# Router sigmoid as silu(l)/l, the last sum of the attention on GpSimd, and another order of the stages

### Which function is being tuned?

```python
def ffn(x):                                   # x: layer norm of the stream
    logits = x @ W_gate_router                # 8 experts
    scores = sigmoid(logits)
    _, sel = top_k(scores + expert_bias, 2)
    w = take_along_axis(scores, sel)
    w = w / (w.sum(-1, keepdims=True) + 1e-20)
    shared = silu(x @ Wg_s) * (x @ Wu_s) @ Wd_s
    h = silu(x @ Wg[e]) * (x @ Wu[e])         # e: the two experts of each token
    return shared + sum_e(w[e] * (h @ Wd[e]))

x = x + 0.5 * ffn(layernorm(x))
x = x + attention(layernorm(x))               # feature map elu + 1, running sums of k*v over
                                              # 256 tokens; inside: layernorm(y) * gamma + beta
x = x + 0.5 * ffn(layernorm(x))
```

### Which lines change?

The exponential of the negative logit, the sum with 1 and the reciprocal give way to: the logit moved away from zero by 1e-15 (two VectorE operations), its silu on ScalarE, its reciprocal on VectorE, and the product of the two. The next transpose into that PSUM bank waits for the logit's second operation instead of for the exponential. `end_x2` moves from VectorE to GpSimd. The three plans and the places of the attention chunks have new numbers.

```diff
-            def in_exp(s):
-                act.wait_ge(logits_ready, s + 1)
-                need(act, w_made, s)
-                act.activation(exp_neg[:], ps_f[:, 0:TILES * E].rearrange("p (i e) -> p i e", e=E), ACT.Exp,
-                               scale=-1.0).then_inc(exp_made, 1)
+            def in_silu(s):
+                act.wait_ge(logit_read, 2 * s + 2)
+                need(act, sel_chain, SEL_LAST * (s - 1) + 1)
+                act.activation(logit_silu[:], logit[:], ACT.Silu).then_inc(logit_silu_made, 1)
...
+            def in_logit(s, k):
+                logits = ps_f[:, 0:TILES * E].rearrange("p (i e) -> p i e", e=E)
+                if k == 0:
+                    dve.wait_ge(logits_ready, s + 1)
+                    need(dve, logit_read, 2 * s)
+                    dve.tensor_scalar(away[:], logits, 0.0, 2.0 * OFF_ZERO, ALU.is_ge, ALU.mult
+                                      ).then_inc(logit_read, 1)
+                if k == 1:
+                    dve.wait_ge(logit_read, 2 * s + 1)
+                    need(dve, logit_silu_made, s)
+                    need(dve, logit_inverted, s)
+                    dve.scalar_tensor_tensor(out=logit[:], in0=away[:], scalar=-OFF_ZERO, in1=logits,
+                                             op0=ALU.add, op1=ALU.add).then_inc(logit_read, 1)
+                if k == 2:
+                    dve.wait_ge(logit_read, 2 * s + 2)
+                    need(dve, sel_chain, SEL_LAST * (s - 1) + 1)
+                    dve.reciprocal(logit_inv[:], logit[:]).then_inc(logit_inverted, 1)
...
             def in_sel(s, k):
                 if k == 0:
-                    dve.wait_ge(exp_made, s + 1)
-                    ins = dve.tensor_scalar(denom[:], exp_neg[:], 1.0, None, ALU.add)
-                if k == 1:
-                    ins = dve.reciprocal(score[:], denom[:])
+                    dve.wait_ge(logit_silu_made, s + 1)
+                    dve.wait_ge(logit_inverted, s + 1)
+                    ins = dve.tensor_tensor(score[:], logit_silu[:], logit_inv[:], ALU.mult)
...
-            def end_x2(c):      # VectorE
-                dve.wait_ge(z_scaled, c + 1)
-                dve.tensor_tensor(x2[c][:], z_gamma[:], x2[c][:], ALU.add).then_inc(x2_made, 1)
+            def end_x2(c):      # GpSimd
+                pool.wait_ge(z_scaled, c + 1)
+                pool.tensor_tensor(x2[c][:], z_gamma[:], x2[c][:], ALU.add).then_inc(x2_made, 1)
...
             def in_yT(s):
-                need(pe, exp_made, s)
+                need(pe, logit_read, 2 * s)
```

The part of the plans that holds ScalarE's functions with a table, a slot (silu, router) and an attention chunk (exponential), old and new; the attention's places are counted from the chunk's own place:

```diff
-    in_exp -2.76, silu 0.58 1.02 2.23 3.83 3.89 5.11 5.66         # slot, 7 places long
+    in_silu 1.44, silu 0.87 1.79 3.48 4.04 4.54 5.52 7.68
-    ("att_exp:0", 2.66), ("att_exp:1", 2.91),
+    ("att_exp:0", 4.47), ("att_exp:1", 4.80),
-ATT_STEP = [8.67, 19.01, 29.62, 43.61, 53.98, 64.58, 75.00, 85.59]
+ATT_STEP = [8.38, 18.82, 32.83, 43.37, 53.83, 64.37, 74.85, 85.40]
```

More of the change, by code:

```diff
@@ L22 @@
 TOP_FILL = 3.0e38
+OFF_ZERO = 1e-15
 SLOTS = [(1, 0), (1, 1), (1, 2), (1, 3), (2, 0), (1, 4), (2, 1), (1, 5),
@@ L30 @@
 SLOT_PLAN = [
-    ("in_stat", -6.34), ("in_aggr", -5.86), ("in_norm", -5.61), ("in_hi", -4.23), ("in_rstd", -4.19),
-    ("in_yT", -4.17), ("in_lo", -3.90), ("in_route", -2.91), ("in_exp", -2.76), ("in_sel:0", -1.64),
[9 rows of a table removed]
+    ("in_rstd", -11.24), ("in_stat", -6.78), ("in_aggr", -6.62), ("in_lo", -3.93), ("in_yT", -3.82),
+    ("in_norm", -3.21), ("in_route", -2.76), ("in_logit:0", -2.21), ("in_hi", -1.84), ("up:0", -1.07),
[9 rows of a table added]
 ]
 FIRST_PLAN = [
-    ("in_rstd", -37.48), ("in_stat", -33.68), ("in_aggr", -32.41), ("start_route", -28.78),
-    ("in_norm", -27.48), ("in_yT", -18.75), ("start_consts", -16.61), ("in_route", -15.43),
[11 rows of a table removed]
+    ("in_stat", -144.87), ("in_norm", -130.59), ("in_aggr", -127.91), ("start_route", -108.04),
+    ("in_yT", -105.35), ("in_route", -102.21), ("start_ffn:0", -98.76), ("in_lo", -93.85), ("up:0", -90.32),
[12 rows of a table added]
 ]
 ATT_PLAN = [
-    ("att_stat", 0.13), ("att_aggr", 0.28), ("att_norm", 1.13), ("att_rstd", 1.49), ("att_lo", 1.54),
[8 rows of a table removed]
-    ("end_oT", 11.31), ("end_res", 11.43), ("end_stat", 11.51), ("end_aggr", 11.52), ("end_proj", 11.77),
-    ("end_rstd", 12.14), ("end_x2", 12.79), ("end_norm", 13.00), ("end_zg", 13.30),
+    ("att_rstd", -4.53), ("att_kv:0", -2.69), ("att_kv:1", -2.48), ("att_kv_lo:0", -2.04), ("att_kv:2", -1.87),
+    ("att_kv:3", -1.09), ("att_stat", -0.49), ("att_aggr", -0.16), ("att_mul:0", 0.54), ("att_kv_lo:1", 0.98),
+    ("att_lo", 1.31), ("att_yT", 1.94), ("att_qkv:0", 2.16), ("att_feat:0", 2.32), ("att_norm", 2.98),
[6 rows of a table added]
+    ("end_o_lo", 10.16), ("att_cum_copy:3", 10.57), ("end_res", 10.95), ("end_oT", 11.17), ("end_stat", 11.27),
+    ("end_aggr", 11.38), ("end_proj", 11.57), ("end_o_hi", 12.57), ("end_norm", 14.62),
 ]
-ATT_STEP = [8.67, 19.01, 29.62, 43.61, 53.98, 64.58, 75.00, 85.59]
+ATT_STEP = [8.38, 18.82, 32.83, 43.37, 53.83, 64.37, 74.85, 85.40]
 def broadcast_free(ap, axis, n):
@@ L179, in macaron_kernel @@
         fyT_lo = [sb(f"fyT_lo{i}", [P, CHUNK], F32R) for i in range(2)]
-        exp_neg, denom, score, biased, rest = (
-            sb(n, [P, TILES, E]) for n in ("exp_neg", "denom", "score", "biased", "rest"))
+        away, logit, logit_inv, logit_silu, score, biased, rest = (
+            sb(n, [P, TILES, E]) for n in ("away", "logit", "logit_inv", "logit_silu", "score", "biased", "rest"))
         top_val, top_two = sb("top_val", [P, TILES, 8]), sb("top_two", [P, TILES, 8])
@@ L225, in macaron_kernel @@
         fyT_ready, fyT_hi_made, fyT_lo_made = sem("fyT_ready"), sem("fyT_hi_made"), sem("fyT_lo_made")
-        logits_ready, exp_made, w_made, w_ready = (
-            sem("logits_ready"), sem("exp_made"), sem("w_made"), sem("w_ready"))
+        logits_ready, logit_read, logit_inverted, logit_silu_made, w_made, w_ready = (
+            sem("logits_ready"), sem("logit_read"), sem("logit_inverted"), sem("logit_silu_made"), sem("w_made"),
+            sem("w_ready"))
         sel_chain = sem("sel_chain")
@@ L240, in macaron_kernel @@
         z_ready, z_added, z_scaled, x2_made = sem("z_ready"), sem("z_added"), sem("z_scaled"), sem("x2_made")
-        SEL_LAST = 11
+        SEL_LAST = 10
         def by_rows(w):
@@ L364, in end_zg @@
                                    ).then_inc(z_scaled, 1)
+            def end_x2(c):
+                pool.wait_ge(z_scaled, c + 1)
+                pool.tensor_tensor(x2[c][:], z_gamma[:], x2[c][:], ALU.add).then_inc(x2_made, 1)
             walk({"in_rstd": in_rstd, "att_rstd": att_rstd, "end_rstd": end_rstd, "att_beta": att_beta,
-                  "att_kv": att_kv, "att_kv_lo": att_kv_lo, "att_mul": att_mul, "end_zg": end_zg})
+                  "att_kv": att_kv, "att_kv_lo": att_kv_lo, "att_mul": att_mul, "end_zg": end_zg, "end_x2": end_x2})
         @block.scalar
@@ L463, in _ @@
             walk({"start_route": start_route, "start_ffn": start_ffn, "start_att": start_att, "in_norm": in_norm,
-                  "att_norm": att_norm, "end_norm": end_norm, "in_hi": in_hi, "in_exp": in_exp, "silu": silu,
+                  "att_norm": att_norm, "end_norm": end_norm, "in_hi": in_hi, "in_silu": in_silu, "silu": silu,
                   "att_hi": att_hi, "att_exp": att_exp, "att_kv_hi": att_kv_hi, "att_cum_copy": att_cum_copy,
@@ L551, in in_sel @@
                 if k == 0:
-                    dve.wait_ge(exp_made, s + 1)
-                    ins = dve.tensor_scalar(denom[:], exp_neg[:], 1.0, None, ALU.add)
+                    dve.wait_ge(logit_silu_made, s + 1)
+                    dve.wait_ge(logit_inverted, s + 1)
+                    ins = dve.tensor_tensor(score[:], logit_silu[:], logit_inv[:], ALU.mult)
                 if k == 1:
-                    ins = dve.reciprocal(score[:], denom[:])
+                    ins = dve.tensor_tensor(biased[:], score[:], broadcast_free(ebias_b[:], 1, TILES), ALU.add)
                 if k == 2:
-                    ins = dve.tensor_tensor(biased[:], score[:], broadcast_free(ebias_b[:], 1, TILES), ALU.add)
-                if k == 3:
                     for i in range(TILES):
                         ins = dve.max(top_val[:, i, :], biased[:, i, :])
+                if k == 3:
+                    ins = dve.tensor_copy(top_two[:, :, 0:2], top_val[:, :, 0:2])
                 if k == 4:
-                    ins = dve.tensor_copy(top_two[:, :, 0:2], top_val[:, :, 0:2])
-                if k == 5:
                     need(dve, w_made, s)
@@ L567, in in_sel @@
                         ins = dve.match_replace(rest[:, i, :], top_two[:, i, :], biased[:, i, :], -TOP_FILL)
-                if k == 6:
+                if k == 5:
                     ins = dve.scalar_tensor_tensor(out=picked[:], in0=rest[:], scalar=-TOP_FILL, in1=score[:],
                                                    op0=ALU.is_equal, op1=ALU.mult)
```

(15 more changed lines are left out.)

### What does the profiler show before the change?

One profiled execution on the slowest core, in us unless ns is written; L12 is line 12 of the kernel. 1 busy time (PEld: TensorE's weight loads), 2 busy tenths in 40 slices (PEclk: granted clock), 3 DMA queues, 4 the chain that ended last, 5 costly groups with the idle time before them and its releaser, 6 DMA issues.

```text
span 406.2 us, 7115 instructions
## 1 busy us (share of the span) xinstructions
PE 361.7 (89%) x2317; PEld 308.5 (76%) x2317; DVE 333.9 (82%) x973; ACT 218.9 (54%) x430; POOL 217.4 (54%) x331
## 2 busy tenths in 40 slices
PE   0899999798879997899978989998889899978996
PEld 0688898686768886688867878887768788866986
DVE  2479699987997988779887997998869979886753
ACT  3455756478147553584377629563783575444430
POOL 3011379269735881538738955794589368812000
PEclk9999999999999999999999999999999999999999
DMA  8700000000000000000000000000000000000000
GB/s 183 177 12 0 2 0 3 0 2 0 1 2 1 2 27 2 0 2 13 16 0 0 2 3 25 2 2 0 2 27 2 0 2 2 27 0 27 1 27 26
DMA packets 13244, 6.29 MB, mean 15 GB/s; under 512 B 3636, under 2 KB 13208, under 8 KB 13208
## 3 DMA queue, kind: packets, MB, share of 16 engines
q1 hardware_dynamic: 10696, 4.96, 4.8%
q10 hardware_dynamic: 2512, 0.89, 0.9%
HBM read 3.75 MB, written 2.10 MB: 14 GB/s over the span
## 4 chain that ended last, share of the span: by engine, by line
POOL 46%; issue 29%; PE 18%; ACT 3%; DVE 2%; DMA 1%; POOLq 0%; ACTq 0%
POOL prod L356 23%; PE ps_down L756 5%; POOL kv_lo L346 4%; POOL rstd_F L314 4%; POOL kv L338 3%; POOL z_gamma L363 3%; POOL x L331 2%; POOL rstd_Z L314 2%; PE ps_gate L726 2%; POOL rstd_A L314 2%; PE ps_gate L727 1%; PE ps_up L726 1%; PE ps_gate L728 1%; PE ps_up L727 1%; PE ps_up L728 1%
## 5 line engine op out<-in xcount | busy, mean ns | idle before, releaser
L756 PE MATMUL ps_down<-wd,hidden 128*128 128x128 f32 (+1 forms) x896 | 109.5, 276 | 3.9 <-DVE hidden L601 3.9
L756 PEld LDWEIGHTS ps_down<-wd,hidden 128*128 128x128 f32 (+1 forms) x896 | 106.4, 192 | 8.4 <-DVE hidden L601 5.5
L356 POOL TENSOR_TENSOR prod<-qk_feat,kv_cum 128x288 f32<-128x288 f32 x128 | 98.9, 815 | 5.8 <-ACT kv_cum L457 5.8
L431 ACT ACTIVATE silu_g<-ps_gate 128x512 f32<-128x512 f32 (+1 forms) x112 | 64.0, 595 | 59.4 <-PE ps_gate L728 57.4
L594 DVE TENSOR_TENSOR gated<-silu_g,ps_up 128x512 f32<-128x512 f32 x96 | 65.1, 679 | 16.3 <-ACT silu_g L431 14.6
L601 DVE TENSOR_TENSOR hidden<-gated,ps_w 128x512 f32<-128x512 f32 x96 | 64.6, 676 | 1.7 <-PE ps_w L721 1.6
L726 PE MATMUL ps_gate<-fyT_hi,wg_hi 128*128 128x512 f32 (+1 forms) x112 | 48.7, 434 | 0.1
L726 PE MATMUL ps_up<-fyT_hi,wu_hi 128*128 128x512 f32 (+1 forms) x112 | 45.7, 408 | 2.9 <-DVE hidden L594 2.1
L631 DVE TENSOR_REDUCE num_den<-prod 128x144 f32<-128x1152 f32 x32 | 42.6, 1338 | 6.2 <-POOL prod L356 6.2
L727 PE MATMUL ps_gate<-fyT_lo,wg_hi 128*128 128x512 f32 (+1 forms) x112 | 44.7, 399 | 0.0
L727 PE MATMUL ps_up<-fyT_lo,wu_hi 128*128 128x512 f32 (+1 forms) x112 | 44.4, 396 | 0.0
(11 more groups left out here) (141 smaller groups left out, 764.7 us busy)
## 6 DMA issues: line engine op xcount, KB each, us to landing
x<-in_L_attn_x SPq DMA_DIRECT2D x8, 256.0 KB, 5.2
out<-x SPq DMA_DIRECT2D x8, 256.0 KB, 2.3
wg_raw<-in_L_ffn_Wg ACTq DMA_DIRECT2D x1, 384.0 KB, 5.2
wd<-in_L_ffn_Wd SPq DMA_DIRECT2D x8, 48.0 KB, 4.9
wu_raw<-in_L_ffn_Wu ACTq DMA_DIRECT2D x1, 384.0 KB, 7.0
wqkv_raw<-in_L_attn_Wq SPq DMA_DIRECT2D x1, 64.0 KB
wo_raw<-in_L_attn_Wo SPq DMA_DIRECT2D x1, 64.0 KB
gamma_b<-in_L_attn_gamma SPq DMA_DIRECT2D x1, 64.0 KB
```

What stands on the lines that cost most here:

```text
L356: last = pool.tensor_tensor(dst.rearrange("p (r v f) -> p r v f", r=R, f=HD), broadcast_free(qf, 2, V1), broadcast_free(cum, 1, R), ALU.mult)
L431: act.activation(silu_g[b][0:rows, :], ps_gate[b][0:rows, :], ACT.Silu).then_inc(silu_made, 1)
L756: last = pe.matmul(ps_down[:, i * P:(i + 1) * P], hidden[0:rows, m, i * P:(i + 1) * P], wd[0:rows, m, :], start=(m == 0 and i == 0), stop= ...
```

### How fast was the old version?

| | before |
|---|---|
| median of 3 runs | 407.09 us |
| the profiled execution's own time | 408.29 us |
| its span | 406.2 us |
| PE (TensorE) busy | 361.7 us, 89% |
| DVE (VectorE) busy | 333.9 us, 82% |
| ACT (ScalarE) busy | 218.9 us, 54% |
| POOL (GpSimd) busy | 217.4 us, 54% |
| granted TensorE clock | 1.00 of full speed throughout |

### Faster or slower?

Run time went up by 3.7%.

The kernel after took 420.11 us (median of 4 runs, 418.5 to 424.24), the kernel before 406.66 us beside it (405.18 to 407.84): 13.5 us slower. The ratio is 1.0366 with a 95% interval of 1.0316 to 1.0415; this is an estimate over all eight runs, and the ratio of the two medians alone is 1.033.

What follows compares the result with a forecast made beforehand. TensorE and VectorE, busy 89% and 82% of the span, were taken to bound the kernel together. From 407.1 us, 8 for silu waits and 3 for the sum's wait came off, 3 for delays went back: about 399 us, range 391 to 408.

Steps and rivals of the forecast that it cites:

- some delay: GpSimd's sums delaying the attention's products, the longer router chain and the first slot's early routing-weight wait: 3 us back.
- a rival of one chance in seven at 412 us: TensorE, strictly in order, waits half a microsecond more in 16 slots and 8 attention chunks: 412 us, chance 0.14.
- its 3 us for the first slot: In the slower case, a first slot 3 us longer, on top of TensorE's waits in slots and chunks.
- The 38 table loads that become about 18: On ScalarE, only the attention's exponentials still need the other table; some 20 loads, 25.7 us of ScalarE, go.
- half to two thirds of VectorE's 14.6 us of waiting for silu: VectorE's 15 waits for silu, up to 2.2 us each: 7 to 10 us taken back, 8 in the sum.
- VectorE's work was said to stay as it was: On VectorE, the last sum leaves, 11.9 us, and the router's chain gains 11.3 us: its work hardly changes.
- 3 of the 7.5 us that VectorE waited for GpSimd before it: VectorE's wait leaving with the last sum: 3 us counted as gained, because part will show elsewhere.

### Why was the prediction wrong?

The forecast was 399 us, faster; the kernel got 3.7% slower. The main cause is TensorE's clock, which the forecast never looked at. The profile of the kernel before shows the full clock; in the kernel after 34.2 us of the profiled span run at 1.2 GHz, half of full speed. With useless matmuls put into TensorE's waits and around the router's matmuls, and nothing else changed, the clock went to 0.996 and the time from 420.1 to 411.3 us (ratios to the kernel before of 1.037 and 1.013): about 9 of the 13.5 us. The page "TensorE: Matmul & The Clock Gate" of the Trainium skill (Terms) puts the penalty at the throttled time times one minus the clock's share; by that the estimate would be 17 us. The measured 9 us are less. Part of the slow matmuls may have run where TensorE would have waited anyway, and the added matmuls have a price of their own, up to 3.7 us by an estimate; how the two share the difference was not measured. The second cause is the new sigmoid itself, which gains nothing for the removed table loads and has a longer chain on VectorE.

- The sum has no term for the new order's effect on TensorE beyond some delay; its harm was only a rival of one chance in seven at 412 us. This is the step that cost most. The rival saw that TensorE would wait more often in its fixed order, half a microsecond in each slot and chunk (with its 3 us for the first slot that adds up to 15 us on 399, so 414 and not 412). But the waits for the attention's result came to 4.52, 3.57 and 3.55 us in single pieces, each with the clock at half right behind it or 1.4 us later, and the clock fell five times more beside the router's matmuls. The forecast priced no fall of the clock. The first slot was not 3 us longer: TensorE reaches its first attention result at 74.7 us before and 75.1 us after, and in the first slot no wait for the routing weights shows; the new plan has their transpose behind that slot's fourth gate and up step (`up:3`), not ahead of it.
- The long waits have a cause in the trace that the forecast did not have. Ahead of each of them the router's small product on VectorE took 2.7 us in place of 0.2, and ended within 0.06 us of the end of GpSimd's run of products; the attention's result came as much later. This was read from the traces and not tested by an edit, but the two other traces of the new order show the same: with the old sigmoid there are four such waits, each behind a small operation of 3.0 to 3.4 us, and with the clock held up the longest wait left, 2.63 us, stands behind one of 2.7 us.
- The new order is not bad in all respects. With the clock held up it took 411.3 us; the new sigmoid and the moved sum in the old order took 415.5 us, 2.6% more than the kernel before, at clocks of 0.988 to 0.996. Taken in this order the parts are 2.6% for the new operations, 1.2% back from the order with the clock held, and 2.3% for the clock. The old sigmoid put into the new order took 438.9 us, 8.3% more than the kernel before, at a clock of about 0.94, with ten table loads more than before.
- The 38 table loads that become about 18 were counted rightly, and ScalarE's busy time fell by 26 us. That half to two thirds of VectorE's 14.6 us of waiting for silu would come back with them, 8 us in the sum, was the wrong step of the sum. With the new sigmoid alone in the old order, the clock held and 20 loads gone, VectorE still waited 13.0 us for silu, and a new 7.8 us for the logit's silu, and the kernel took 1.8% more than before (1.2% to 2.4%). The forecast had not traced the waits to the loads that would go: in the stretch traced, the router's load and the one behind it ended while VectorE had work of its own.
- VectorE's work was said to stay as it was, and its busy total did: 333.9 and 334.4 us. But the sum that left and the operations that came are not at the same place. With the new sigmoid alone in the old order the router's longer chain stands ahead of the attention's last reductions and puts off the attention's result, for which TensorE waits, by 0.75 us in the chunk traced; five chunks that can be compared are 0.76 us longer on average, which over eight makes about 6 us, an estimate.
- The sum on GpSimd was forecast to give back 3 of the 7.5 us that VectorE waited for GpSimd before it. Alone it took 405.9 us, 1% less than the kernel before beside it and as much as the kernel before took elsewhere, so it did no harm. That wait went, but VectorE's wait for the attention's exponential rose from 3.8 to 13.3 us, so no gain can be told from the spread between runs.
- The 1.3% that remain above the kernel before with the clock held are not taken apart: the router's longer chain, the remaining waits for the attention's result (8.9 us beside the added matmuls) and the added matmuls themselves are all in it.

### What carries over to other kernels?

Ask of every wait which instruction ends it, and whether that very instruction goes away; a total of waiting is no measure of what a removed load was worth. When an in-order engine's program is laid out anew, look first for where TensorE will stand still in one piece and where its small matmuls gather: the granted clock of the trace then belongs into the sum, for here what came behind the waits cost more than what was left with the clock held up. Look at single instances and not only at means: a mean of 763 ns hid three operations of 2.7 us, and each put off what TensorE waited for. A small operation on VectorE's critical chain is best not placed beside a long run of GpSimd's products without a look at how long it takes there. A few matmuls of no use in a wait are a cheap test of the clock as a cause; eighty of them still left the kernel 9 us faster.

### What was not expected of the hardware?

- The clock fell not only behind waits of 3.5 to 4.5 us. It fell at 181.6 and at 342.1 us in the kernel after, behind a wait of 0.27 us, where the attention's projections and the router's matmuls of 8 columns stand together; at 262.89 us, with the same matmuls and a wait of 0.28 us, it did not. In the old order with the new sigmoid alone it fell behind waits of 1.97 and 1.94 us for the attention's result, but not behind a third of 1.94 us, and the kernel before waited 2.30 us in the place of the first at full clock.
- The same small operation of VectorE takes very different times. The router's product of 128x32 elements took 763 ns on average in the kernel after: 0.18 to 0.19 us in eight instances, 0.44 to 0.56 us in five, and 2.7 us in three. The operations on the logit that read PSUM took 175 and 179 ns on average, never over 0.19 us. In the kernel before, the `biased` sum took 0.19 us in eight of sixteen instances and 1.19 to 1.31 us in five, and the copy `top_two` once 3.52 us in place of 0.16 to 0.52. All of these that took over 1 us ended within 0.06 us after an operation of GpSimd ended; the copy of 3.52 us, ended at 109.00 us with GpSimd's run at 108.98, stands ahead of the wait of 2.30 us, and with the sum on GpSimd alone the copy took 0.50 us and the wait 1.19 us. That the operation stands still until GpSimd is done is what these times suggest; no run tested it.
